# A two-layer tower's delta-rule phase: a turn written out in a line with side tasks in other places, and v's transposes evicted on ScalarE alone

## What was changed

The loops over quads in the turns of four engines are written out as straight sequences, and GpSimd's inline code becomes functions. Tasks stand in other places in the four streams. ScalarE scales and evicts both banks of v's transposes (`values_scaled`); VectorE's version is gone. GpSimd's root of the key norms moves from ahead of the scatter to behind the group's copies. On TensorE the betas move behind the third transpose of v, the mix of outputs behind the last quad, the gates between key norms and propagators. Cut to the core, with the guards `if head:`, `if solve:`, `if tail:` left out:

```diff
 # GpSimd, turn
-output_scales(t); old norms kept; answers kept (PT)
-for k in range(K_QUADS):
-    if k == 2: decay masks
-    squares of quad k
-second_norm(t); decays scaled 0..2; query squares; rr = r2 ** 0.5; sent(t)
-group moved; group kept; tokens kept (xnK)
+output_scales(t); answers_kept(gi); squares_of(n, 0); old_norms_kept(gi)
+decay_masks(n); squares_of(n, 1..5)
+second_norm(t); decays_scaled(n, 0..2); query_squares(n); sent(t)
+tokens_kept(n); group_moved(gi); group_kept(gi, n); key_roots(n)
 # TensorE, turn
-q0; q1; values_turned(0); gates_and_decay_inputs; q2; values_turned(1); betas; q3; values_turned(2); q4; q5
-outputs_turned(t); decays(0, 1); q6; outputs_mixed(t); decays(2, 3); q7
-propagators(0); decays(4, 5); key_norms(0); propagators(1); key_norms(1); key_norms(2); propagators(2)
-gram(0); gates(0); rows_turned(t); gates(1); gram(1); router(t); query_norms; gram(2)
+q0; q1; values_turned(0); gates_and_decay_inputs; q2; values_turned(1); q3; values_turned(2); betas; q4; q5
+outputs_turned(t); decays(0, 1); q6; decays(2, 3); q7; outputs_mixed(t)
+propagators(0); decays(4, 5); key_norms(0); key_norms(1); gates(0); propagators(1); key_norms(2)
+propagators(2); gates(1); rows_turned(t); gram(0); router(t); gram(1); query_norms; gram(2)
 # ScalarE
 def values_scaled(gi, m):
     if m == 0:
         act.wait_ge(s["br_ready"], OPEN + gi + 1)
-    act.wait_ge(s["vt_full"], OPEN + (gi * PER + m) * NB + 2)
-    for j in range(HT, H):
-        ins = act.activation(C[:, m, j, :], bank[v_bank(m) + 1][0:MICRO, (j - HT) * HD:(j - HT + 1) * HD], ACT.Copy,
-                             scale=br[:, m, j:j + 1])
-    ins.then_inc(s["c1_ready"], 1)
+        act.wait_ge(s["o_full"], OPEN + gi * 2)
+    for b in range(NB):
+        act.wait_ge(s["vt_full"], OPEN + (gi * PER + m) * NB + b + 1)
+        for j in range(HT):
+            ins = act.activation(C[:, m, HT * b + j, :], bank[v_bank(m) + b][0:MICRO, j * HD:(j + 1) * HD],
+                                 ACT.Copy, scale=br[:, m, HT * b + j:HT * b + j + 1])
+        ins.then_inc(s[f"c{b}_ready"], 1)
 # ScalarE, turn (cs = conv_start, rates = the Sigmoid, Sigmoid, Ln of decay and beta)
-cs0; cs1; values 0; cs2; silu0; values 1; cs3; rates; silu1; values 2; cs4; silu2; cs5; silu3; outputs_turned
-cs6; silu4; exponentials(0..3); cs7; silu5; silu6; silu7; exponentials(4, 5); gates(0); rows_turned; gates(1)
+cs0; values 0; cs1; cs2; silu0; values 1; cs3; rates; silu1; values 2; silu2; cs4; cs5; silu3; outputs_turned
+cs6; silu4; exponentials(0..3); cs7; silu5; silu6; exponentials(4, 5); silu7; rows_turned; gates(0); gates(1)
 # VectorE
-def values_scaled(gi, m):
-    dve.wait_ge(s["vt_full"], OPEN + (gi * PER + m) * NB + 1)
-    dve.tensor_tensor(C[:, m, 0:HT, :], bank[v_bank(m)][0:MICRO, :].rearrange("p (h c) -> p h c", h=HT),
-                      bc(br[:, m, 0:HT], 2, HD), ALU.mult).then_inc(s["c0_ready"], 1)
 def value_scales(n):
     dve.wait_ge(s["rr_ready"], OPEN + n + 1)
+    dve.wait_ge(s["c0_ready"], OPEN + n * PER)
     dve.wait_ge(s["c1_ready"], OPEN + n * PER)
 # VectorE, turn: decay_inputs from quad 1 (behind its first tap) to behind quad 0;
 # the parts of norm_factor, outputs_added, second_statistics, rows_normed and gates(1) a few places later;
 # values_scaled of quads 2, 3, 4 left out
```

More of the change, by code:

```diff
@@ L321, in inverse_turned, with output_scales @@
                 .then_inc(s["inverted"], 1)
+        def output_scales(t):
+            pool.wait_ge(s["o_mean"], OPEN + t + 1)
+            pool.tensor_tensor(rms[:, 3], rms[:, 2], phalf[0:ROWS, 0:H], ALU.pow).then_inc(s["o_pow"], 1)
+            pool.wait_ge(s["o_pow"], OPEN + t + 1)
+            pool.wait_ge(s["o_gated"], OPEN + 2 * t + 2)
+            for b in range(2):
+                o = O[:, 4 * b:4 * b + 4, :]
+                pool.tensor_tensor(o, o, bc(rms[:, 3, 4 * b:4 * b + 4], 2, HD), ALU.mult).then_inc(s["o_ready"], 1)
@@ new lines, in old_norms_kept, with answers_kept @@
+        def old_norms_kept(gi):
+            pool.wait_ge(s["rq_ready"], OPEN + gi + 1)
+            pool.tensor_tensor(r2_kept[:, :], r2[0:ROWS, 0, :], bc(ones[0:ROWS, 0], 1, H), ALU.mult)\
+                .then_inc(s["r2_moved"], 1)
+        def answers_kept(gi):
+            pool.wait_ge(s["ptc_ready"], OPEN + (gi + 1) * PER * 3)
+            pool.wait_ge(s["o_full"], OPEN + gi * 2)
+            for m in range(PER):
+                pool.tensor_tensor(PT[:, m, :, m * T:(m + 1) * T], PTC[:, m], bc(bc(ones[0:MICRO, 0], 1, T), 1, H),
+                                   ALU.mult).then_inc(s["pt_ready"], 1)
@@ new lines, in decay_masks @@
+        def decay_masks(n, solve):
+            if not solve:
+                pool.wait_ge(s["w_const"], OPEN + W_CONST)
+                pool.wait_ge(s["zeroed"], OPEN + 16)
+            pool.wait_ge(s["g_ready"], OPEN + n + 1)
+            pool.tensor_tensor(g_gt[:, :, :], bc(g[:, :], 2, T), bc(s_gt[:, :], 1, H), ALU.mult)\
+                .then_inc(s["gt_ready"], 1)
+            pool.tensor_tensor(g_le[:, :, :], bc(g[:, :], 2, T), bc(s_le[:, :], 1, H), ALU.mult)\
+                .then_inc(s["gt_ready"], 1)
@@ new lines, in squares_of, with decays_scaled @@
+        def squares_of(n, k, solve):
+            if k == 0 and solve:
+                pool.wait_ge(s["vt_full"], OPEN + n * PER * NB)
+            pool.wait_ge(s["prod_done"], OPEN + n * CQ + k + 1)
+            kind, i, hh = block_of(ORDER[k])
+            for m in range(PER):
+                k_ = KQ[:, m, hh:hh + 4, i:MICRO:NH]
+                ins = pool.tensor_tensor(squares[:, m, hh:hh + 4, i:MICRO:NH], k_, k_, ALU.mult)
+            ins.then_inc(s["k_sq"], 1)
+        def decays_scaled(n, m):
+            if m == 0:
+                pool.wait_ge(s["nbr2_ready"], OPEN + n + 1)
+            pool.wait_ge(s["d_exp"], OPEN + (n * PER + m) * 2 + 2)
+            pool.tensor_tensor(dj[:, m], dj[:, m], bc(nbr2[:, m], 2, T), ALU.mult).then_inc(s["dj_ready"], 1)
+            pool.tensor_tensor(di[:, m], di[:, m], bc(causal[:, :], 1, H), ALU.mult).then_inc(s["di_ready"], 1)
@@ new lines, in query_squares, with key_roots @@
+        def query_squares(n):
+            pool.wait_ge(s["prod_done"], OPEN + n * CQ + KQ_QUADS)
+            pool.wait_ge(s["ks_full"], OPEN + (n + 1) * PER)
+            for m in range(PER):
+                q = KQ[:, m, :, MICRO:GRAM]
+                ins = pool.tensor_tensor(squares[:, 0, :, m * T:(m + 1) * T], q, q, ALU.mult)
+            ins.then_inc(s["q_sq"], 1)
+        def key_roots(n):
+            pool.wait_ge(s["br_ready"], OPEN + n)
+            pool.wait_ge(s["r2_ready"], OPEN + n + 1)
+            pool.tensor_tensor(rr[:, :, :], r2[:, 1:4], phalf[:, :].rearrange("p (a h) -> p a h", h=H), ALU.pow)\
+                .then_inc(s["rr_ready"], 1)
@@ new lines, in sent, with group_moved @@
+        def sent(t):
+            pool.wait_ge(s["slot_ready"], OPEN + t + 1)
+            pool.tensor_tensor(carrier[:, :], nhalf[0:1, 0:1], nhalf[0:1, 0:1], ALU.mult)
+            pool.indirect_dma_start(sorted_x, bass.IndirectOffsetOnAxis(slot[:, 0:1], 0), xrow[:, :], None)\
+                .then_inc(s["scattered"], 16)
+        def group_moved(gi):
+            pool.wait_ge(s["h2_stored"], OPEN + 16 * gi)
+            pool.wait_ge(s["xrow_ready"], OPEN + gi)
+            pool.tensor_tensor(h2[:, :], h_kept[:, :], bc(ones[0:ROWS, 0], 1, D), ALU.mult).then_inc(s["group_moved"], 1)
@@ new lines, in group_kept, with tokens_kept @@
+        def group_kept(gi, n, solve):
+            pool.wait_ge(s["h1_ready"], OPEN + n + 1)
+            if solve:
+                pool.wait_ge(s["group_moved"], OPEN + gi + 1)
+            pool.tensor_tensor(h_kept[:, :], h1[:, :], bc(ones[0:ROWS, 0], 1, D), ALU.mult).then_inc(s["group_kept"], 1)
+        def tokens_kept(n, solve):
+            pool.wait_ge(s["xt_ready"], OPEN + n + 1)
+            if solve:
+                pool.wait_ge(s["gate_full"], OPEN + 2 * n)
+            pool.tensor_tensor(xnK[:, :, :], xnT[:, :, :], bc(bc(ones[:, 0], 1, ROWS), 1, DC), ALU.mult)\
+                .then_inc(s["xk_ready"], 1)
@@ L325, in turn @@
             if tail:
[L326 to L332, removed]
@@ L333, in turn @@
-            if solve:
[L335 to L342, removed]
@@ L343, in turn @@
-            if head:
-                for k in range(K_QUADS):
[L345 to L361, removed]
+                output_scales(t)
@@ L362, in turn @@
+            if solve:
+                answers_kept(gi)
+            if head:
+                squares_of(n, 0, solve)
+            if solve:
+                old_norms_kept(gi)
+            if head:
+                decay_masks(n, solve)
+                squares_of(n, 1, solve)
+                squares_of(n, 2, solve)
+                squares_of(n, 3, solve)
+                squares_of(n, 4, solve)
+                squares_of(n, 5, solve)
             if tail:
@@ L364, in turn @@
             if head:
[L365 to L378, removed]
```

(207 more changed lines are left out.)

## What the kernel has to compute

```python
q = _short_conv(x @ Wq, conv_q).reshape(b, t, h, d)                     # 4 taps, then silu
k = _short_conv(x @ Wk, conv_k).reshape(b, t, nh, h, d).transpose(0, 1, 3, 2, 4)
v = _short_conv(x @ Wv, conv_v).reshape(b, t, nh, h, dv).transpose(0, 1, 3, 2, 4)
beta = 2.0 * jax.nn.sigmoid(x @ Wb)...
g = -jnp.exp(A_log) * jax.nn.softplus(x @ Wa + dt_bias)
q = _l2norm(q) * d ** (-0.5)
k = _l2norm(k)
def step(S, inp):
    S = S * jnp.exp(gt)[..., None, None]
    for i in range(nh):                                                 # nh = 3, h = 8, d = dv = 128
        kS = jnp.einsum('bhd,bhde->bhe', ki, S)
        S = S + bi[..., None, None] * (ki[..., None] * (vi - kS)[:, :, None, :])
    o = jnp.einsum('bhd,bhde->bhe', qt, S)
o = o * jax.lax.rsqrt(jnp.mean(o * o, -1, keepdims=True) + 1e-05) * rms_weight
o = o * jax.nn.silu(gate)
return o.reshape(b, t, h * dv) @ Wo
```

## The kernel as it stood

| what | value |
|---|---|
| median of 3 runs | 3479.16 us (3476.39 to 3481.94) |
| profiled execution, its own time | 3490.36 us |
| span of the profiled execution | 3488.6 us |
| granted TensorE clock, mean | 0.883 |
| busy: PE, PEld | 3002.0 us (86%), 2807.9 us (80%) |
| busy: DVE, ACT, POOL | 1847.4 us (53%), 1599.3 us (46%), 1408.3 us (40%) |

### One profiled run, no edit

The page is one execution under the profiler, slowest core; times in us unless marked ns, Lnnn a source line. Parts: engine busy times, 40 slices in busy tenths (PEclk is TensorE's granted clock), DMA queues, the critical chain, the costliest instruction groups (busy, mean ns, idle before and its releaser), DMA issues. The chain is left out here.

```text
span 3488.6 us, 70054 instructions
## 1 busy us (share of the span) xinstructions
PE 3002.0 (86%) x22484; PEld 2807.9 (80%) x22484; DVE 1847.4 (53%) x6759; ACT 1599.3 (46%) x3725; POOL 1408.3 (40%) x2502
## 2 busy tenths in 40 slices
PE   5799998899998899998899998894999588884985
PEld 4789888889888889888888888884999577774885
DVE  3665566665566665556665566641233278884001
ACT  3464555654555654555655555632233133331342
POOL 1555445455445455445454445451011133432110
PEclk7899989999989999889999889987999777776998
DMA  3001000000000000000000000001888400001886
GB/s 145 18 19 21 9 20 15 17 19 20 9 20 14 18 19 20 9 20 14 19 19 15 14 20 13 16 18 45 311 327 329 142 18 18 19 16 40 299 297 217
DMA packets 200077, 231.97 MB, mean 66 GB/s; under 512 B 144990, under 2 KB 174823, under 8 KB 185675
## 3 DMA queue, kind: packets, MB, share of 16 engines
q1 hardware_dynamic: 189483, 218.67, 19.8%
q0 software_dynamic: 10528, 12.47, 1.3%
HBM read 198.19 MB, written 32.82 MB: 66 GB/s over the span
## 5 line engine op out<-in xcount | busy, mean ns | idle before, releaser
L893 DVE SCALAR_TENSOR_TENSOR d_y<-d_bank,d_taps,d_y 128x102 f32<-128x102 f32 (+2 forms) x3696 | 942.7, 320 | 593.9 <-ACT d_y L738 579.4
L445 PE MATMUL d_bank<-d_xnT,d_wqkv 128*128 128x111 f32 x4928 | 666.9, 290 | 33.6 <-ACT d_xnT L731 15.5
L445 PEld LDWEIGHTS d_bank<-d_xnT,d_wqkv 128*128 128x128 f32 x4928 | 639.5, 207 | 49.3 <-ACT d_xnT L731 19.8
L738 ACT ACTIVATE d_y<-d_bank,d_taps 128x111 f32<-128x111 f32 x1232 | 331.7, 359 | 271.2 <-PE d_bank L445 269.1
L795 ACT ACTIVATE d_C<-d_bank 111x512 f32<-111x512 f32 x396 | 232.0, 598 | 327.6 <-PE d_bank L568 154.3
L360 POOL TENSOR_TENSOR d_V<-d_KQ 128x148 f32<-128x148 f32 x396 | 164.8, 448 | 352.3 <-ACT d_KQ L752 347.6
L1364 PE MATMUL m_bank<-m_xT,m_w 128*128 128x128 f32 x2592 | 304.3, 278 | 2.2 <-ACT m_xT L1396 1.1
L1364 PEld LDWEIGHTS m_bank<-m_xT,m_w 128*128 128x128 f32 x2592 | 298.9, 195 | 3.6 <-issue 1.9
L311 POOL TENSOR_TENSOR d_dj<-d_dj,d_g_gt 96x26 f32<-96x26 f32 (+12 forms) x572 | 249.0, 435 | 44.8
L308 POOL TENSOR_TENSOR d_g_gt<-d_dj 96x26 f32<-96x26 f32 (+12 forms) x572 | 235.1, 411 | 46.6 <-DMA d_dj<-lanes_in 3.5
L1374 PE MATMUL m_bank<-m_w,m_hid 128*128 128x256 f32 x864 | 202.2, 389 | 25.1 <-issue 14.0
(11 more groups left out here) (244 smaller groups left out, 5611.2 us busy)
## 6 DMA issues: line engine op xcount, KB each, us to landing
m_w<-in_m0w SPq DMA_DIRECT2D x27, 2048.0 KB
m_w<-in_m1w SPq DMA_DIRECT2D x54, 1024.0 KB
m_w<-in_m0w SPq DMA_DIRECT2D x27, 1024.0 KB
d_xin<-in_x SPq DMA_DIRECT2D x22, 333.0 KB, 2.9
d_wqkv<-in_wqkv SPq DMA_DIRECT2D x2, 3584.0 KB
m_xr<-sorted_x SPq DMA_DIRECT2D x54, 128.5 KB, 6.4
d_dj<-lanes_in SPq DMA_DIRECT2D x22, 294.0 KB, 5.0
lanes_out<-d_di SPq DMA_DIRECT2D x22, 294.0 KB, 2.5
```

Source lines behind the costliest of these rows:

```text
L445: ins = pe.matmul(conv_bank(k)[:, j * ROWS:(j + 1) * ROWS], wqkv[:, c, blk * 128:(blk + 1) * 128], xnT[:, c, :], start=c == 0, stop=c == D ...
L738: ins = act.activation(y[:, k % 3, j, :], conv_bank(k)[:, j * ROWS:(j + 1) * ROWS], ACT.Copy, scale=taps[:, 4 * ORDER[k] + j, TAPS - 1:TAPS])
L893: ins = dve.scalar_tensor_tensor(yv, pv, taps[:, 4 * ORDER[k] + j, TAPS - 1 - sh:TAPS - sh], yv, ALU.mult, ALU.add)
```

## On the chip

The edit saved 5.5% of the run time.

The kernel after took 3285.11 us (median of 4 runs, 3282.36 to 3289.46) against 3477.77 us before beside it; the ratio is 0.9445, 95% interval 0.9429 to 0.9461. The profiled execution spans 3280.5 us.

A forecast was written before the change was run, and what follows sets the result against it. TensorE's order was taken to set the delta phase's pace, losing about 8.1 us a turn to waits. Terms summed to 1 to 5 us saved a turn, likeliest 2, so 40 us over 20 turns: 3439 us, range 3385 to 3490.

The forecast's parts named there:

- The clock as a side remark: Key norms on TensorE: with no gap there the granted clock may stay up, up to 2.6 us more, an estimate.
- the 2.0 us gap ahead of the key norms: TensorE before the key norms: silu and squares of the sixth quad come earlier, so this 2.0 us wait goes.
- ScalarE's last scaling of v: First half of the turn: it lands about when VectorE's did, near 1090.6 instead of 1091.8.
- the 4.1 us wait ahead of the first decays: TensorE before the first decay product, waiting for v's scaling: the 4.1 us shrink little.
- a wait of the second decays for ScalarE's outputs: TensorE, two instructions on: part of the 4.1 us wait reappears at the second pair of decay products.
- The betas' 2.0 us wait: TensorE before the betas, now behind one more quad and transpose: the 2.0 us go, mostly into the conv quads behind.
- The Gram products wait: TensorE at the Gram products: they lose the gates between them and wait about 1 us.
- The way to slower: Fifth quad 2.4 us later, GpSimd's 4.18 us root delaying later taps: 1.5 us a turn more, 3510 us; slower 0.22.

## Looking back

### Why the prediction was wrong

The forecast was 40 us less, 3439 us; measured were 193 us less, 3285 us. The direction held; the size missed by a factor of nearly five, in one term above all.

**The main cause.** Of 9.7 us that a turn of the delta phase lost, 6.2 us are busy time of TensorE with the same matmuls, at a granted clock that rose from 0.91 to 0.98; only 3.5 us are waits. Before, TensorE ran about 19 us of each 105 us turn at half clock (1.2 GHz), after about 4 of 96. What held the clock down in the second half of the turn were the key norms, 24 matmuls with one moving column each under a full load of weights: in the kernel before, with nothing changed but 96 moving columns in place of one, the time fell from 3479.81 to 3385.19 us. The change got a gain of the same kind by order and by shorter waits. Three of its parts, put back one at a time into the kernel after, each brought busy time back: the old order of key norms, propagators, gates and first Gram product 2.7 us a turn (3333.43 us, its waits unchanged), the mix of outputs ahead of the last quad 1.3 us (3354.86 us), VectorE's share of v's scaling 2.9 us (3365.24 us).

Half-clock time of a steady turn, in us, summed from the granted clock of each microsecond of the profiled execution (a turn starts at the tokens' matmuls):

| kernel | tokens to first decays | decays to key norms | from the key norms on |
|---|---|---|---|
| before | 3 | 4 | 12 |
| before, key norms 96 columns wide | 4 | 4 | 2 |
| the same, the wait ahead of the first decays filled | 6 | under 1 | 2 |
| after | under 1 | 2 | 2 |
| after, key norms and gates in the old order | under 1 | 5 | 5 |
| after, mix of outputs ahead of the last quad | 0 | under 1 | 7 |
| after, VectorE scaling its bank of v again | 7 | under 1 | 4 |

**The clock as a side remark.** The forecast said that the clock "may also stay up" and priced that at up to 2.6 us a turn, from the key norms' own 6.00 us against 1.72 for half as many, and then took 2 us a turn for everything. The same half clock lay on the propagators (3.31 us instead of 1.72), on the Gram products (3.40 instead of 2.18) and on quads and decays in the first half. This is the term of the sum that was mis-sized: 2.6 us at most was allowed, 6.2 were measured. (Its "32 key-norm products" are 32 records of 16 matmuls; the ratio is not touched by that.)

**What the clock fell on.** The forecast tied it to the 2.0 us gap ahead of the key norms. With that gap filled by throwaway matmuls in the kernel before, the time stayed at 3481.27 us against 3475.30 beside it, and 32 key-norm records at 6.00 us; with wide key norms the gap stayed at 2.05 us and the clock at 1.00. The gap isn't the cause by itself. It isn't harmless either: with the mix of outputs put back ahead of the last quad the wait returned (2.05 us a turn), and 1.3 us of that turn's 3.4 us more were busy time. The Trainium skill, in TensorE: Matmul & The Clock Gate, section "HAM oscillation — how this bites in real kernels", tells of a clock that falls when TensorE waits between bursts of work. The runs here contradict that as the whole explanation: with the key norms and gates in their old order the clock fell from 1.00 with TensorE busy for 16 us on end, and for this kernel the measurement decides.

**The first half of the turn.** The forecast had ScalarE's last scaling of v end 1.2 us ahead of VectorE's old time, the 4.1 us wait ahead of the first decays shrinking little, and part of it reappearing as a wait of the second decays for ScalarE's outputs. The scaling ended 2.9 us earlier: in the turns read, 22.3 us behind the tokens' matmuls instead of 25.2. The wait shrank to 2.6 us and hangs on GpSimd's decay mask instead, which before had been ready only 1.0 us ahead of the scaling; the second wait never appeared. Taking VectorE out of the scaling matters far more than its 0.68 us each says. With the first bank of v back on VectorE the kernel after took 3365.24 us, as TensorE waited 3.3 us a turn for a scaling that stood behind taps, and half-clock time ahead of the first decays went from under 1 to 7 us. The cost of a side task in a full stream is its place in the queue.

**What held.** The betas' 2.0 us wait went, and 2.1 us of new waits stand in front of the conv quads, as forecast; no run shows that the one became the other. The 2.0 us ahead of the key norms went. The Gram products wait, but 0.4 us, not 1 us.

**The way to slower.** GpSimd's root of the key norms did end late, and VectorE waited 8.0 us a turn for it. TensorE's waits show nothing of it, as VectorE had slack behind it: in the next 34 us of the turn read it stood waiting for ScalarE for 12 us. The 3510 us that the forecast gave this way lay outside its own range, which ended at 3490.

**The turns that were read.** The turns before run at 103.1 to 106.5 us in a pattern that repeats every five, with granted clocks from 0.93 to 0.89 over the same work; the mean is 105.3. The forecast's rows of v's scaling come from a turn of 104.8 us in which TensorE ran ahead of the first decays at full clock all the time, where the mean turn has 3 us at half clock. So they showed nothing of what the clock cost there.

What stays open is why the clock fell where it did in the first half. VectorE's scaling and the waits for it bear on it, as the run with that scaling put back shows; but with wide key norms and the 4.1 us wait filled in the kernel before, half-clock time only moved, from behind the wait to ahead of it (10 us a turn became 8, 3385.19 us became 3378.35, not told apart), with new waits in the run.

### What to carry to other kernels

Before pricing a reorder, compare the granted clock of the stage with 1.00: twice the difference is the share of time at half speed, and if TensorE is busy in it, half of that time can, by this estimate, be won with no instruction removed; here 15 us less at half clock gave 6.2 us less busy time. Look for runs of matmuls with few moving columns; spread them among wide ones, or widen them where the weight load hides the extra columns. Read several turns, not one, and price a side task moved off a full engine by the wait for its place in the stream, not by its duration.

### What the runs showed of the hardware

- The clock fell to its lower level, and stayed there, while TensorE was busy without a gap on matmuls with one moving column and the propagators and Gram products among them: 14.00 us busy of 14.00, granted clock 0.51. With 96 moving columns in place of one it stayed at 1.00 there.
- Widening them from 1 to 96 columns of fp32 cost almost nothing at full clock: 32 records took 3.27 us wide and 3.28 us narrow, with the loads of their weights busy for 3.11 and 3.14 us of it, and a whole kernel became 2.6% faster.
- Filling a 2.0 us wait with throwaway matmuls of 96 columns did not lift the clock behind it (0.91 over the steady turns with and without; ratio 1.0016).
